# First layer of a four-layer graph network: bias and edge sums added by DVE behind PE, in place of bias and identity products on PE

### What does this kernel compute?

```python
out = h @ W_self.T + b_self
for rid in range(8):
    w = (edge_type == rid).astype(h.dtype)
    msgs = h_src * w[:, None] @ W_rel[rid].T
    agg = jax.ops.segment_sum(msgs, dst, num_segments=N)
    deg = jax.ops.segment_sum(w, dst, num_segments=N)
    out = out + agg / jnp.maximum(deg, 1.0)[:, None]
x = jax.nn.relu(out)
mu = jnp.mean(x, axis=-1, keepdims=True)
var = jnp.mean(jnp.square(x - mu), axis=-1, keepdims=True)
xn = (x - mu) * jax.lax.rsqrt(var + LN_EPS)
return xn * gamma + beta
...
x = _layernorm(x + _L0_gnn_ref(x, edge_index, edge_type_8, ...), axis=-1)
```

### What does the change do?

The three bias products and the four identity products of a step are gone from PE. DVE reads each group's psO, adds the bias row and writes y (add_bias); for the slot group it then adds acc to y in place (add_messages). Relu on ACT now works in place on y, behind add_bias, or behind add_messages for the slot group. In DVE's order add_bias stands at three places and add_messages behind second_stats. ACT's and PE's order of parts is as before. The bias is loaded to all partitions as one more row.

```diff
--- before.py
+++ after.py
@@ -149,8 +149,8 @@
         wgat = sb("wgat", [P, 3, TW])
         rows = {k: sb("row_" + k, [P, D]) for k in (
             "L0_gnn_gamma", "L0_gnn_beta", "L1_gnn_gamma0", "L1_gnn_beta0", "L1_gnn_gamma1", "L1_gnn_beta1",
-            "L3_gnn_b2", "L3_gnn_gamma", "L3_gnn_beta")}
-        biases = {k: sb("bias_" + k, [1, TS, D]) for k in ("L0_gnn_b_self", "L1_gnn_b_l0", "L1_gnn_b_l1")}
+            "L3_gnn_b2", "L3_gnn_gamma", "L3_gnn_beta", "L0_gnn_b_self")}
+        biases = {k: sb("bias_" + k, [1, TS, D]) for k in ("L1_gnn_b_l0", "L1_gnn_b_l1")}
         same = sb("same", [P, TP])
         lead = sb("lead", [P, TP])
         weight = sb("weight", [P, TP])
...
@@ -1001,14 +1002,9 @@
                         u = s.n * 3 + q
                         ps = psO[(s.par + q) % 2]
                         pe.wait_ge(s_ev, u + 1)
-                        wait(pe, s_y, u - 1)
-                        t.matmul(ps[:, :], ones[0:1, :], biases["L0_gnn_b_self"][0:1, :, :], start=True, stop=False)
-                        if q == 2:
-                            pe.wait_ge(s_sum, s.n * TS + TS)
+                        wait(pe, s_bias, u - 1)
                         for j in range(TS):
-                            if q == 2:
-                                t.matmul(ps[:, j * P:(j + 1) * P], ident[:, :], acc[:, s.par * TS + j, :], start=False, stop=False)
-                            m = t.matmul(ps[:, j * P:(j + 1) * P], xT[:, q, j * P:(j + 1) * P], wself[:, :], start=False, stop=j == TS - 1)
+                            m = t.matmul(ps[:, j * P:(j + 1) * P], xT[:, q, j * P:(j + 1) * P], wself[:, :], start=True, stop=True)
                         m.then_inc(s_out, 1)
 
                     def transposes(s, q):
@@ -1064,10 +1060,12 @@
                     def relu(q):
                         def part(s):
                             g = GROUPS[q]
-                            act.wait_ge(s_out, s.n * 3 + q + 1)
-                            if q == 0:
-                                wait(act, s_app1, free(s, 1))
-                            sc.activation(y[s.par][:, g * TS:(g + 1) * TS, :], psO[(s.par + q) % 2][:, :], ACT.Relu).then_inc(s_y, 1)
+                            if q == 2:
+                                act.wait_ge(s_full, s.n + 1)
+                            else:
+                                act.wait_ge(s_bias, s.n * 3 + q + 1)
+                            ys = y[s.par][:, g * TS:(g + 1) * TS, :]
+                            sc.activation(ys, ys, ACT.Relu).then_inc(s_y, 1)
                         return part
 
                     def first_std(s):
@@ -1123,7 +1121,7 @@
                     def scan(k):
                         def part(s):
                             if k == 0:
-                                wait(dve, s_out, free(s, 3))
+                                wait(dve, s_full, s.n - 1)
                                 wait(dve, kept[s.par], (s.n - s.par) * 8)
                             if s.last:
                                 if k == 0:
@@ -1138,6 +1136,22 @@
                             v.scalar_tensor_tensor(acc[:, slot, :], acc[:, (slot - 1) % (2 * TS), :], same[:, bass.ds(n, 1)], psM[k % 2][:, 0:P], ALU.mult, ALU.add).then_inc(s_sum, 1)
                         return part
 
+                    def add_bias(q):
+                        def part(s):
+                            g = GROUPS[q]
+                            ys = y[s.par][:, g * TS:(g + 1) * TS, :]
+                            dve.wait_ge(s_out, s.n * 3 + q + 1)
+                            if q == 0:
+                                wait(dve, s_app1, free(s, 1))
+                            v.tensor_tensor(ys, psO[(s.par + q) % 2][:, :].rearrange("p (j f) -> p j f", j=TS), spread(rows["L0_gnn_b_self"], TS), ALU.add).then_inc(s_bias, 1)
+                        return part
+
+                    def add_messages(s):
+                        ys = y[s.par][:, 0:TS, :]
+                        dve.wait_ge(s_bias, s.n * 3 + 3)
+                        dve.wait_ge(s_sum, s.n * TS + TS)
+                        v.tensor_tensor(ys, ys, acc[:, s.par * TS:(s.par + 1) * TS, :], ALU.add).then_inc(s_full, 1)
+
                     def stats(ch, k, src, s_var):
                         for j in range(U):
                             at = ch.mark(v.bn_stats(st2[:, k, j, :], src[:, j, :]))
@@ -1178,8 +1192,9 @@
                         dve.wait_ge(s_added, s.n + 1)
                         stats(ch2, 1, z[s.par], s_var2)
 
-                    pipelined(dve, [(factors(ch2b, 1, s_std2, s_norm2, s_res), -2), (first_stats, 0), (scan(0), 2), (masks(2), 2), (factors(ch1b, 0, s_std1, s_norm1, s_app1), 0),
-                                    (scan(1), 2), (masks(3), 2), (scale, -1), (scan(2), 2), (masks(0), 3), (add_rest, -1), (second_stats, -1), (scan(3), 2), (masks(1), 3)], ends=3)
+                    pipelined(dve, [(factors(ch2b, 1, s_std2, s_norm2, s_res), -2), (first_stats, 0), (scan(0), 2), (masks(2), 2), (add_bias(0), 1), (factors(ch1b, 0, s_std1, s_norm1, s_app1), 0),
+                                    (scan(1), 2), (masks(3), 2), (add_bias(1), 1), (scale, -1), (scan(2), 2), (masks(0), 3), (add_rest, -1), (add_bias(2), 1), (second_stats, -1),
+                                    (add_messages, 1), (scan(3), 2), (masks(1), 3)], ends=3)
             edges_gathered()
             slots_moved()
             closing([*loaded, *stored, *kept, *rest_], c)
```

More of the change, by code:

```diff
@@ L881, in gnn_kernel @@
                           "transposed", "evacuated", "product_ready", "relu_done", "chain1", "chain1b", "chain2", "chain2b", "residual_ready",
-                          "var1", "std1", "norm1", "applied1", "added", "var2", "std2", "norm2", "result_ready", "carry_ready", "cleared", "rows_recorded")
+                          "var1", "std1", "norm1", "applied1", "added", "var2", "std2", "norm2", "result_ready", "carry_ready", "cleared", "rows_recorded",
+                          "biased", "messages_added")
             (s_iota, s_mask, s_etr, s_eev, s_msg, s_sum, s_tr, s_ev, s_out, s_y, s_ch1, s_ch1b, s_ch2, s_ch2b, s_rest, s_var1, s_std1, s_norm1, s_app1,
-             s_added, s_var2, s_std2, s_norm2, s_res, s_carry, s_set, s_rows) = rest_
+             s_added, s_var2, s_std2, s_norm2, s_res, s_carry, s_set, s_rows, s_bias, s_full) = rest_
             GROUPS = (1, 2, 0)
@@ L2455, in gnn_kernel @@
                 closing([*loaded, *x3_loaded, *kept, *stored, *rest_], c)
-PREP_LOADS = 16 * (6 + 2 + 2 + 2 + 4 + 2 + 3 * 3 + 9 + 3 * TS)
+PREP_LOADS = 16 * (6 + 2 + 2 + 2 + 4 + 2 + 3 * 3 + 10 + 2 * TS)
 _INS = ["x", "src", "dst", "edge_type_8", "edge_weight",
```

### What does the profiler show before the change?

The page is one execution under the profiler, slowest core; times in us unless marked ns, Lnnn a source line. Parts: engine busy times, 40 slices in busy tenths (PEclk is TensorE's granted clock), DMA queues, the critical chain, the costliest instruction groups (busy, mean ns, idle before and its releaser), DMA issues. The chain is left out here.

```text
span 7243.0 us, 93312 instructions
## 1 busy us (share of the span) xinstructions
PE 3970.1 (55%) x19082; PEld 2844.0 (39%) x19082; DVE 4977.6 (69%) x15919; ACT 3484.6 (48%) x8305; POOL 4013.0 (55%) x3633
## 2 busy tenths in 40 slices
PE   4877899999958776665424255166794501510000
PEld 1344566666635554444312133155794401410000
DVE  5788566566565665665767578588547697877997
ACT  0022366666656775554545455377542363245333
POOL 3773465565547775776665677500373074466454
PEclk9999999999978887666555555588896555555555
DMA  4100122222224443443445466499893563454332
GB/s 182 58 0 0 49 82 72 80 81 74 78 79 148 159 161 131 123 122 100 145 126 138 122 173 177 152 339 334 298 334 130 180 207 121 138 175 155 100 95 76
DMA packets 437980, 995.13 MB, mean 137 GB/s; under 512 B 107916, under 2 KB 112911, under 8 KB 437788
## 3 DMA queue, kind: packets, MB, share of 16 engines
q1 hardware_dynamic: 330076, 841.47, 33.5%
q0 software_dynamic: 107712, 151.72, 9.4%
HBM read 519.71 MB, written 480.26 MB: 138 GB/s over the span
## 5 line engine op out<-in xcount | busy, mean ns | idle before, releaser
L524 POOL DMA_INDIRECT xrow<-T,gidx x588 | 615.8, 1047 | 710.4 <-POOLq L547 507.4
L524 POOL DMA_INDIRECT r_X<-E,gidxb x392 | 410.5, 1047 | 236.6 <-issue 108.4
L983 PE MATMUL psX<-mask,X 128*128 128x512 f32 x784 | 422.9, 667 | 134.1 <-ACT eT L1053 119.0
L1408 PE MATMUL r_psO<-bias_L_gnn_b_l,ones 1*128 1x512 f32 x400 | 280.5, 787 | 324.8 <-ACT r_xT L1437 324.7
L487 ACT ACTIVATE sd<-var,epsc 128x4 f32<-128x4 f32 (+2 forms) x500 | 150.1, 300 | 625.1 <-DVE var L505 450.3
L996 PEld LDWEIGHTS psM<-wrel,eT 128*128 128x128 f32 x3136 | 402.0, 202 | 90.3 <-issue 90.3
L1138 DVE SCALAR_TENSOR_TENSOR acc<-acc,same,psM 128x128 f32<-128x128 f32 x196 | 68.1, 347 | 524.5 <-PE psM L996 520.8
L524 POOL DMA_INDIRECT X<-in_x_dram,srcidx x196 | 218.6, 1115 | 369.5 <-PE psX L983 303.7
L1667 ACT ACTIVATE r_X<-r_X,weightb 128x128 f32<-128x128 f32 x588 | 213.7, 398 | 390.7 <-DMA r_X<-E,gidxb 254.7
L996 PE MATMUL psM<-wrel,eT 128*128 128x128 f32 x3136 | 400.9, 283 | 0.0
L2296 POOL DMA_INDIRECT out_dram<-r_s_res,outidx x200 | 208.8, 1044 | 267.2 <-ACT r_s_res L492 220.7
(11 more groups left out here) (412 smaller groups left out, 14808.8 us busy)
## 6 DMA issues: line engine op xcount, KB each, us to landing
T<-r_lin_out SPq DMA_DIRECT2D x100, 544.0 KB, 6.9
r_s_own<-T SPq DMA_DIRECT2D x150, 272.0 KB, 2.8
T<-n_tout SPq DMA_DIRECT2D x50, 544.0 KB, 3.6
r_lin_nodes<-T SPq DMA_DIRECT2D x50, 544.0 KB, 5.9
T<-r_s_tout SPq DMA_DIRECT2D x100, 272.0 KB, 2.1
r_fin_nodes<-T SPq DMA_DIRECT2D x50, 544.0 KB, 3.8
GS<-r_s_acc SPq DMA_DIRECT2D x98, 264.0 KB, 2.1
ES<-zeros SPq DMA_DIRECT2D x50, 512.0 KB
```

Of the source, the lines that this page charges most:

```text
L524: pool.indirect_dma_start(out=dst, out_offset=None, in_=table, in_offset=bass.IndirectOffsetOnAxis(ap=index, axis=0), bounds_check=last, o ...
L983: m = t.matmul(psX[:, half * 512:(half + 1) * 512], X[:, s.par * TS + k, :], mask[:, k % 2, half * 512:(half + 1) * 512], start=True, stop ...
L1408: t.matmul(ps[:, :, :], ones[0:1, :], biases[f"L1_gnn_b_l{k_}"][0:1, :, :], start=True, stop=False)
```

### What were the times without the change?

| what | us |
|---|---|
| measured, median of 3 | 7243.65 |
| profiled execution: its time | 7244.71 |
| profiled execution: span of the core | 7243.0 |
| first layer: first to last start of the wself products | 799.5 to 2105.9 |
| in 850 to 2050 us of the span: PE busy | 1085.15 of 1200 |
| DVE busy in the same stretch | 731.14 |
| ACT busy in the same stretch | 743.62 |
| Pool busy in the same stretch | 716.17 |

### What did the forecast say?

PE, busy 90%, bounds the first layer except its wait for ACT's eT copy; 4.2 us more less 2.1 us makes 2.1 us a step, 70 to 100 us over 49 steps: 7330 us, range 7260 to 7420.

### Did it help?

The edit cost 1.5% of the run time.

The changed kernel takes 7352.98 us, median of 4 runs (7344.77 to 7357.12), against 7242.71 us for the kernel before: a ratio of 1.015, 95% interval 1.0137 to 1.0162, or 110 us slower. All of it is in the first layer. From the first to the last start of its wself products the core took 1306 us before (from 799.5 to 2105.9 us of the span) and 1416 us after (from 796.2 to 2211.8 us). Divided by 49 steps that is 26.7 and 28.9 us a step, so 2.2 us more.

The account below looks back on a forecast made before the run.

Parts of the forecast that it names:

- collision between DVE's statistics and Pool: First layer, DVE's statistics beside Pool: they may lose up to 0.7 us a step.
- The main cause: ACT before the eT copy: the waiting slot group's Relu brings add_messages 0.6, Relu 0.6 and first_norm 2.4 us onto the chain.
- The gain on PE: PE, first layer: only two of three bias products lie where PE sets the pace, gaining about 2.1 us a step.
- The cost on the chain: DVE's second statistics, var, ACT's sd, eT copy, PE's masked product: 4.2 us a step more (0.6 + 0.6 + 0.6 + 2.4).
- The 0.6 us ahead of the statistics: DVE: the slot group's add_bias stands ahead of the second statistics and puts 0.6 us on var.
- The clock: PE idling some 8 us in a row each step may cost a little more at the lower granted clock; no size given.

### Why was the prediction right?

The forecast was 7330 us, between 7260 and 7420, and slower; measured were 7353 us. Its cause was the right one, and two terms of its sum were off in opposite directions. That they nearly cancelled is luck.

The sum itself, 4.2 less 2.1 us over 49 steps, gives 103 us. The forecast made 70 to 100 us of it by naming up to 0.7 us a step of collision between DVE's statistics and Pool; that comes out only if the 0.7 us is taken off the cost, and read as a cost it would have made 103 to 137 us. Measured were 110 us.

**The main cause.** ACT's Relu of the slot group (the third group of four tiles, the one that takes the edge sums) waits for DVE's add of the edge sums, which DVE does only after the second layer norm's statistics. Behind that Relu ACT has, in its fixed order, the second half of the first scaling, the square root and the copy of eT, the masked edge rows, that PE waits for. In one step of the changed kernel the copy ends 4.66 us behind DVE's variance, in one step before the change 1.56 us behind it; on the mean of all steps between 850 and 2050 us it is 4.7 and 1.4 us. Runs show that this order is the cause: with that Relu alone moved behind the square root on ACT the kernel took 7236.9 us, 116 us less than the changed kernel and no slower than the kernel before; with all products left on PE and only a wait that puts the Relu behind the variance, the kernel before took 7411 us, 168 us more.

**The gain on PE: right.** The forecast counted two of the three bias products, about 2.1 us a step, since the third and the identity products run ahead of a wait. Between the first and the third scan of a step, where PE sets the pace, the trace went from 12.15 to 10.07 us. The time that PE lost elsewhere turned into waiting: its wait for eT went from 2.6 to 7.5 us a step.

**The cost on the chain: too large by about 1 us.** The forecast added 4.2 us a step: 0.6 for the bias add ahead of the statistics, and 3.6 for the add of the sums, Relu and scaling behind them. From the third scan (DVE's third addition to the running sum in a step) to the end of the copy it was 9.39 us before and 12.51 us after in single steps, so 3.1 us, and 3.4 us more on the mean of all steps. The 0.6 us ahead of the statistics never came through: the variance ended 7.83 us behind the scan before and 7.85 us after. A small DVE operation there takes 1.89 us before and 1.42 us after instead of the 0.17 us of the like ones behind it, since it ends only when Pool's add of the residual ends; the added instruction merely used up part of that wait. In every step of the stretch, in both kernels, the variance ended 0.63 to 0.64 us behind the end of Pool's add, which started 3.8 us behind the third scan before and 3.9 us after on the mean, so Pool and not DVE's own work set the time of the variance. Of the rest, most is that such instructions start before the record of the one in front has ended: Relu took 0.54 and the scaling 2.31 us from start to start, and the square root, once 0.5 us ahead of the copy, now starts 0.2 us ahead of it.

**The clock: named, not priced.** The forecast said that PE's long wait "may cost a little more at the lower granted clock". It costs about 1.0 us a step, some 50 of the 110 us; this is read from the lengths of PE's products, and no run changed the clock alone. Behind its waits of 7.5 us on the mean the masked product (PE's first product on a tile of edges) takes 3.70 to 3.75 us (1.96 us at 2.4 GHz) in all 41 steps between 850 and 2050 us, and between 1300 and 1500 us the message products take 3.04 us (1.95) in four steps of seven; together 6.3 us a step on the mean, where the kernel before had 5.3. This also shrank the gain: with the seven products left out on PE and nothing put in their place the kernel took 7171 us, 72 us less and not 103.

**The collision with Pool.** The statistics themselves kept their 2.40 us beside Pool's add, and the small operation behind them waited for it before the change and after. A larger collision stood one place further on. With the add of the sums moved ahead of the statistics and nothing else changed, the kernel took 7322 us, 31 us less than the changed kernel: that add, with both inputs in SBUF, met Pool's 3.4 us add and went from 0.69 to 4.15 us. The Trainium skill, "SBUF — State Buffer", section "SBUF: two separate sides", states that a DVE operation with two SBUF inputs and a GpSimd operation that reads SBUF exclude each other for a whole instruction; by that rule, the trace agrees: the add ended 0.56 us behind Pool's. With the sums added by the instruction that takes the product out of PSUM, the slot group's bias left on PE, and three adds a step on DVE, the kernel took 7172.8 us: as fast as with PE's products simply gone. So three adds a step on DVE cost nothing that can be measured here; the cost was where the Relu behind them stood.

### What carries over to other kernels?

When every engine runs a fixed order of parts, ask of each part that gets a later input what stands behind it on its own engine; here a 0.7 us add behind the statistics held up four parts of ACT, and the kernel lost 110 us. Work taken from the engine with the highest busy share is worth only what lies outside its waits, here 2.1 us a step of seven products, and part of that goes back when the longer wait lowers the clock of what follows. An add that takes a product out of PSUM can take a second term with it for nothing (0.68 us with the bias row or with the edge sums), and in the one step where it fell inside Pool's add it was not held up as the add of two SBUF tensors was (0.69 against 4.15 us).

### What did the runs show of the hardware that was not expected?

The add of two SBUF tensors on DVE (128x512) took 0.69 us by itself and 4.15 us, median of 50, where Pool's 128x1536 add ran; the statistics (2.40 us) kept their time with Pool's add running beside them, and so did, in the one step where it lay wholly inside Pool's add, the add with one input in PSUM (0.69 us). The time that PE spends at 1.2 GHz behind a wait is not fixed: in the kernel before, behind two waits of 2.38 us, the masked product took 1.96 us in one step (at 2.4 GHz) and 3.45 us in another, and behind 2.70 us it took 3.54 us. Nor does it keep growing with the wait. The masked and the message products together took 5.4 us on the mean behind waits of 2.6 us, 6.1 us behind 4.7 us (products left out on PE), 6.5 us behind 5.3 us (the Relu only made to wait) and 6.3 us behind 7.5 us (the changed kernel), where two lengths of the message products, 2.0 and 3.0 us, mostly alternate from step to step. What sets which of them comes was not tried.
